# First projection of a four-stage transformer kernel: rotating even and odd dimensions held on the same partitions

## The chip, the cores and the metric

The program runs on one core of one Trainium2 chip, in one launch. The metric is device time in microseconds from the first to the last instruction of the program, as the runtime reports it; smaller is better. All sizes are fixed, and all tensors are float32 in HBM.

## The reference, cut to what matters

The reference is a stack of two transformer layers over 4 batches of 1024 tokens with 256 features. The first layer is attention with 16 heads of 16 dimensions and rotary positions, then a feed-forward block on half of the tokens; the second is another attention, with a geometric bias, and a mixture of 8 experts. Only the beginning of the first attention is touched by the change:

```python
q = (x @ wq).reshape(B, T, H, D)                  # H = 16, D = 16
lat = x @ w_down                                  # 256 -> 128
k = (lat @ wk_up).reshape(B, T, H, D)
v = (lat @ wv_up).reshape(B, T, H, D)
x1, x2 = x[..., 0::2], x[..., 1::2]               # rotation of q and of k
out = jnp.stack([x1 * c - x2 * s, x1 * s + x2 * c], axis=-1).reshape(x.shape)
scores = jnp.einsum('bqhd,bkhd->bhqk', q, k) * scale
```

Here c and s are the cosine and sine of the position times a frequency that depends on the pair of dimensions. The scores are a sum over the dimensions, so the order in which the dimensions of a head stand is free, as long as q and k have the same.

## The kernel before, in words

The program has six stages, one after the other, with a barrier of all engines between them: projections of layer 0, attention of layer 0, the feed-forward block on half of the tokens, projections of layer 1, attention of layer 1, the experts. The change lies in `projections`, which serves both layers, and in the arrangement of the weights on the host (`lay_out`). It changes the branch for layer 0; the branch for layer 1 keeps its values.

The stage works on one batch of 1024 tokens at a time, in a hardware loop of four turns. Features lie on the partitions and tokens along the free axis, in two blocks of 512. `jobs` (built by `proj_jobs`) is the list of PSUM results of one batch, and every engine walks through this same list in its order. A job fills one of four PSUM banks (`bank[:, r % 4]`), and PE waits with job r until the bank of job r - 4 is emptied. For layer 0 the list is: two blocks of latents (`lat`, emptied by ScalarE), then for each half `c` of the features q and k, each in two blocks, and for each block two jobs: the projection and the "swapped" projection, then eight value jobs (`v`, emptied by ScalarE). The swapped one uses a second weight matrix (`wqs`, `wks`) in which every even column changes places with its odd neighbour, since the rotation needs both members of a pair on the same partition.

VectorE multiplies the projection by the cosine and the swapped projection by the signed sine (L377), both straight from PSUM into the buffer `rt`, and adds the two products (L383) into `full_piece(i)`, one of two buffers. A "piece" is one such result of 128 partitions and 512 tokens; there are eight in a batch. Then ScalarE writes the high part of the piece, rounded to a shorter float, into `nat` (`split_high`, L277), and GpSimd writes what is left of it, the low part (L245), also into `nat`. VectorE may fill a buffer `full_piece(i)` only after GpSimd is done with piece i - 2.

SyncE stores the pieces from `nat` to the scratch tensor `qk_parts` in HBM. It does so after every second piece (`NST` = 4 times a batch), each time with two DMAs of 64 partitions (L214), and after the last value job it stores the values to `v_parts` (L219). ScalarE waits, before it overwrites a part of `nat`, until this part has been stored for the batch before. At the end of a batch PE transposes the next batch's tokens (`transpose_tokens`), ScalarE copies them to `xT`, and GpSimd issues the load of the tokens after that. The stage ends when SyncE has seen all stores land.

Within `projections`, the even and odd members of a pair stand side by side in a head, four heads interleaved: row 4 x dimension + head of a group of 64.

## Time and profile before

| | us |
|---|---|
| median of 3 runs | 2439.8 (2431.82 to 2447.58) |
| profiled execution, its own time | 2448.24 |
| its span, first to last instruction | 2446.6 |
| PE busy | 1983.0 (81%) |
| VectorE (DVE) busy | 1320.5 (54%) |
| ScalarE (ACT) busy | 1012.0 (41%) |
| GpSimd (POOL) busy | 492.3 (20%) |

The profile is one execution. PE is the matmul engine and PEld its loading of weights, SP is SyncE. L383 is line 383 of the kernel. In a row in order of time the columns are: start, length, engine, line, operation, output <- inputs, shapes, number of instructions merged into the row, and in brackets the time that the engine had been idle before and what it waited for. In a row of a stretch the columns are: the stretch and its length, the busy time of PE, PEld, DVE, ACT and POOL with the number of instructions in brackets, the granted clock of PE as a share of 2.4 GHz, the mean busy share of the 16 DMA engines, and GB/s. In a row of a group by line: the busy time in total, the mean of one in ns, the idle time before them and what ended it. In a row of durations: shortest, median and longest in ns, the first and the last start in us. The first projection stage runs from the start of the span to 161.46 us.

### The profile page before, as it was taken

The page shows a single profiled execution, that of the slowest core. Times are in us where ns is not written, and L with a number is a line of the kernel's source. Part 1 is how long each engine was busy: PE and PEld are TensorE (multiplying, and loading weights), DVE is VectorE, ACT ScalarE, POOL GpSimd, SP SyncE. Part 2 cuts the span into 40 slices and gives each one's busy share as a digit, 9 for nine tenths or more (in the row PEclk, how much of TensorE's full clock was granted, in tenths as well). Part 3 has the DMA queues.
Part 4 walks back from the last instruction along what each step waited for, and adds up shares of the span by engine and source line. Part 5 has one row for each costly group of instructions (what it writes and reads, how often), then busy time and mean ns, then how long its engine had stood idle before and what let it go on. Part 6 is the DMA issues. An engine that isn't in the chain of part 4 may idle for free. (4 is left out here: it accounts for less than half of the span.)

```text
span 2446.6 us, 31178 instructions
## 1 busy us (share of the span) xinstructions
PE 1983.0 (81%) x11090; PEld 1344.8 (55%) x11090; DVE 1320.5 (54%) x2086; ACT 1012.0 (41%) x2122; POOL 492.3 (20%) x441
## 2 busy tenths in 40 slices
PE   7947999999986687748755999999999464999990
PEld 3424565555643576645533556565554263888880
DVE  3546777767762566654544776766664251222225
ACT  2312766666663444314220665666666210111111
POOL 2330001001011443223230211312223216000005
PEclk9976999999998788878975999999999756999995
DMA  6777332333300211025768343353340244656534
GB/s 186 201 196 129 71 70 53 79 81 88 78 22 22 88 43 43 26 70 179 239 197 144 64 81 80 67 120 73 83 89 19 91 152 147 200 187 199 190 126 142
DMA packets 156622, 269.88 MB, mean 110 GB/s; under 512 B 16865, under 2 KB 95617, under 8 KB 156513
## 3 DMA queue, kind: packets, MB, share of 16 engines
q1 hardware_dynamic: 143168, 235.53, 36.1%
q0 software_dynamic: 7632, 24.91, 3.3%
q10 hardware_dynamic: 5712, 8.00, 1.7%
q8 instruction: 67, 1.10, 0.2%
q14 instruction: 43, 0.34, 0.1%
HBM read 176.10 MB, written 89.67 MB: 109 GB/s over the span
## 5 line engine op out<-in xcount | busy, mean ns | idle before, releaser
L769 ACT ACTIVATE at_probs<-at_bank 128x512 f32<-128x512 f32 (+3 forms) x1536 | 695.0, 493 | 474.5 <-PE at_bank L925 453.5
L814 DVE TENSOR_REDUCE at_mx<-at_bank 128x2 f32<-128x1024 f32 (+3 forms) x640 | 695.8, 1115 | 249.8 <-PE at_bank L885 151.2
L925 PE MATMUL at_bank<-at_qst,at_kst 128*128 128x512 f32 (+3 forms) x1536 | 528.5, 393 | 44.8 <-DMA at_qst<-at_sh 31.3
L885 PE MATMUL at_bank<-at_kst,at_qst 126*128 126x512 f32 (+3 forms) x1536 | 422.8, 374 | 87.2 <-DMA at_qst<-at_page 33.0
L925 PEld LDWEIGHTS at_bank<-at_qst,at_kst 128*128 128x128 f32 x1536 | 272.0, 190 | 321.7 <-ACT at_probs L769 254.0
L885 PEld LDWEIGHTS at_bank<-at_kst,at_qst 126*128 126x128 f32 x1536 | 265.8, 201 | 150.3 <-issue 64.3
L940 PE MATMUL at_bank<-at_probs,at_vaug 128*32 128x512 f32 (+3 forms) x3072 | 328.7, 500 | 0.7
L722 POOL TENSOR_SCALAR at_xr<-at_xr,at_mv,at_rstd 128x256 f32<-128x256 f32 x64 | 77.1, 1217 | 589.4 <-DVE at_rstd L802 589.4
L736 POOL TENSOR_SCALAR_AFFINE_SELECT at_probs<-at_probs 128x512 f32<-128x512 f32 x128 | 81.2, 634 | 505.2 <-ACT at_probs L769 505.2
L1370 ACT ACTIVATE moe_hid<-moe_bank,moe_small 128x256 f32<-128x256 f32 x92 | 38.6, 471 | 338.1 <-PE moe_bank L1563 338.1
L1563 PE MATMUL moe_bank<-moe_xsT,moe_w 128*128 128x256 f32 x736 | 165.4, 384 | 1.2 <-DVE moe_xsT L1472 1.2
L1574 PE MATMUL moe_bank<-moe_w,moe_hid 128*128 128x256 f32 x736 | 162.7, 379 | 0.0
L1563 PEld LDWEIGHTS moe_bank<-moe_xsT,moe_w 128*128 128x128 f32 x736 | 141.7, 193 | 21.3 <-DVE moe_xsT L1472 1.6
L1574 PEld LDWEIGHTS moe_bank<-moe_w,moe_hid 128*128 128x128 f32 x736 | 138.1, 190 | 17.9
L1189 PE MATMUL mod_bank<-mod_w2p,mod_hidp 128*128 128x256 f32 x768 | 103.7, 300 | 32.5 <-DVE mod_z L1133 32.5
L1174 PE MATMUL mod_bank<-mod_xTp,mod_w1p 128*128 128x512 f32 x384 | 97.8, 418 | 29.8 <-ACT mod_gelu L1073 22.5
L1189 PEld LDWEIGHTS mod_bank<-mod_w2p,mod_hidp 128*128 128x128 f32 x768 | 102.0, 209 | 33.6 <-DVE mod_z L1133 33.3
L1050 POOL TENSOR_TENSOR mod_hidp<-mod_gelu,mod_hidp 128x512 fp32r<-128x512 f32 x64 | 85.8, 1365 | 163.3 <-ACT mod_hidp L1078 162.3
L940 PEld LDWEIGHTS at_bank<-at_probs,at_vaug 128*32 128x32 f32 x3072 | 60.9, 108 | 94.9 <-issue 43.2
L245 POOL TENSOR_TENSOR pj_nat<-pj_rt,pj_nat 128x512 fp32r<-128x512 f32 x64 | 86.8, 1361 | 129.3 <-ACT pj_nat L277 129.0
L1480 DVE TENSOR_SCALAR moe_hid<-moe_bank,moe_small 128x256 f32<-128x256 f32 x92 | 40.3, 480 | 124.0 <-PE moe_bank L1563 124.0
L1174 PEld LDWEIGHTS mod_bank<-mod_xTp,mod_w1p 128*128 128x128 f32 x384 | 77.4, 204 | 48.6 <-ACT mod_gelu L1073 23.8
(181 smaller groups left out, 1922.2 us busy)
## 6 DMA issues: line engine op xcount, KB each, us to landing
qk_parts<-pj_nat SPq DMA_DIRECT2D x64, 512.0 KB, 5.5
moe_w<-e_w1T SPq DMA_DIRECT2D x23, 1024.0 KB, 5.5
moe_w<-e_w2T SPq DMA_DIRECT2D x23, 1024.0 KB, 5.5
v_parts<-pj_values SPq DMA_DIRECT2D x8, 2048.0 KB, 9.7
at_qst<-qk_parts SPq DMA_DIRECT2D x64, 256.0 KB
at_kst<-qk_parts SPq DMA_DIRECT2D x64, 256.0 KB
at_vaug<-v_parts SPq DMA_DIRECT2D x26, 512.0 KB, 6.6
pj_xin<-x POOLq DMA_DIRECT2D x10, 1024.0 KB, 10.1
```

The source lines that it names most:

```text
L245: nc.gpsimd.tensor_tensor(out=nat[:, m + 1, c, n * BLK:(n + 1) * BLK], in0=full_piece(i), in1=nat[:, m, c, n * BLK:(n + 1) * BLK].bitcast( ...
L736: nc.gpsimd.affine_select(out=part, in_=part, pattern=[[0, HG], [1, P]], compare_op=ALU.is_ge, fill=zero, base=0, channel_multiplier=-1).t ...
L769: nc.scalar.activation(probs[:, s % 3, j, off:], bank[:, e % 3, off:], ACT.Exp, scale=SCALE).then_inc(s_ex, 1)
L814: nc.vector.tensor_reduce(out=into, in_=src[:, :, 0:nj * w].rearrange("p b (n w) -> p b n w", n=nj), axis=AX.X, op=ALU.max).then_inc(s_rd, 1)
L885: ins = nc.tensor.matmul(dst[:, par, a * w:a * w + w], qst[G % NBUF][0:RMAX, j, qt * P:(qt + 1) * P], kst[G % NBUF][0:RMAX, j, c * BLK:c * ...
L925: nc.tensor.matmul(bank[:, e % 3, off:], kst[G % NBUF][:, j, kt * P:(kt + 1) * P], qst[G % NBUF][:, j, qb * BLK + off:(qb + 1) * BLK], sta ...
L940: ins = nc.tensor.matmul(bank[32 * j:32 * j + 32, 3, off:], vaug[:, G % NBUF, kt, j, :], probs[:, s % 3, j, off:], start=(kt == 0), stop=( ...
L1050: nc.gpsimd.tensor_tensor(out=hidp[:, 1, q // FC, q % FC, :], in0=gelu[:, q % 4, :], in1=hidp[:, 0, q // FC, q % FC, :].bitcast(F32), op=A ...
L1174: ins = nc.tensor.matmul(bank[:, q % 4, :], w1p[:, pw, kc, f * P:(f + 1) * P], xTp[:, px, kc, n * BLK:(n + 1) * BLK], start=(kc == 0 and ( ...
L1189: ins = nc.tensor.matmul(update_bank(t), hidp[:, px, t // 4, f, (t % 4) * P:(t % 4 + 1) * P], w2p[:, pw, f, :], start=(f == 0 and (px, pw) ...
L1563: ins = nc.tensor.matmul(hidden_bank(f), w1[i][:, kc, f * P:(f + 1) * P], xsT[i][:, kc, :], start=(kc == 0), stop=(kc == DC - 1))
L1574: ins = nc.tensor.matmul(bank[:, 6 + i, n * D:(n + 1) * D], hid[i][:, f, n * P:(n + 1) * P], w2[i][:, f, :], start=(f == 0), stop=(f == FC ...
```

## The change

For layer 0, the columns of the q and k weights are ordered on the host so that half `c` = 0 of the result holds all even dimensions and half `c` = 1 all odd ones; the members of a pair then stand on the same partition number of two PSUM banks. The swapped weights, their loads and their jobs are gone. A job fills one bank as before, and VectorE multiplies it by the cosine and by the sine into a new buffer `turned` (two sets of four products). After the job of the odd half it forms two pieces, back to back: cosine product of even minus sine product of odd, and cosine product of odd plus sine product of even. The job order becomes all of q, then all of k, and within each the block outside and the half inside; `piece_of` maps the number of a piece to its place. The stores are made in two lots a batch in place of four, after the fourth and after the eighth piece (`NST`, `PER`), each with eight DMAs of 32 partitions, as one group's rows now lie on 32 partitions of each half. The stage of layer 1 keeps its four lots of two DMAs and its order. The cosine and sine tables have no sign any more. The attention stage, with its loads, is not touched by the diff.

```diff
--- before.py
+++ after.py
@@ -113,10 +113,10 @@
     if layer == 0:
         for n in range(NBLK):
             jobs.append(("lat", n, 0, "act"))
-        for c in range(DC):
-            for kind in ("q", "k"):
-                for n in range(NBLK):
-                    jobs += [(kind, n, c, "dve"), (kind + "_swapped", n, c, "dve")]
+        for kind in ("q", "k"):
+            for n in range(NBLK):
+                for c in range(DC):
+                    jobs.append((kind, n, c, "dve"))
         for t in range(TT):
             jobs.append(("v", t, 0, "act"))
     else:
@@ -143,14 +143,16 @@
         NPJ_ACT = sum(j[3] == "act" for j in jobs)
         NPJ_DVE = sum(j[3] == "dve" for j in jobs)
         NNAT = 2 * NBLK * DC
-        NST = NNAT // NBLK
+        NST = 2 if layer == 0 else 4
+        PER = NNAT // NST
 
 
         if layer == 0:
-            wq = S.sb("wq", [P, DC, D]); wqs = S.sb("wqs", [P, DC, D])
-            wd = S.sb("wd", [P, DC, P]); wk = S.sb("wk", [P, D]); wks = S.sb("wks", [P, D]); wv = S.sb("wv", [P, D])
+            wq = S.sb("wq", [P, DC, D])
+            wd = S.sb("wd", [P, DC, P]); wk = S.sb("wk", [P, D]); wv = S.sb("wv", [P, D])
+            turned = S.sb("turned", [P, 2, 4, BLK])
             rope = S.sb("rope", [P, 2, T])
-            rt = S.sb("rt", [P, 3, 2, BLK])
+            rt = S.sb("rt", [P, 1, 2, BLK])
             lat = S.sb("lat", [P, T])
         else:
             wqkv = S.sb("wqkv", [P, DC, 3 * D]); w12 = S.sb("w12", [P, DC, P])
@@ -178,17 +180,21 @@
         block = S.block()
 
         def full_piece(i):
-            return rt[:, 2 if layer == 0 else 0, i % 2, :]
-
-        NW = 8 if layer == 0 else 7
+            return rt[:, 0, i % 2, :]
+
+        def piece_of(i):
+
+            return (i % 2, 2 * (i // 4), i // 2 % 2) if layer == 0 else (i // 4, 2 * (i // 2 % 2), i % 2)
+
+        NW = 6 if layer == 0 else 7
         NLINE = 17
-        QKS, LNS = 16 * 2, 16
+        QKS, LNS = (16 * DC * NG if layer == 0 else 16 * 2), 16
 
         @block.sync
         def _(sp):
             if layer == 0:
-                pairs = [(wq, W["L0_wq"].rearrange("(c p) n -> p c n", p=P)), (wqs, W["L0_wqs"].rearrange("(c p) n -> p c n", p=P)),
-                         (wd, W["L0_wd"].rearrange("(c p) n -> p c n", p=P)), (wk, W["L0_wk"]), (wks, W["L0_wks"]),
+                pairs = [(wq, W["L0_wq"].rearrange("(c p) n -> p c n", p=P)), 
+                         (wd, W["L0_wd"].rearrange("(c p) n -> p c n", p=P)), (wk, W["L0_wk"]),
                          (wv, W["L0_wv"]), (rope, W["rope"].rearrange("k p t -> p k t"))]
             else:
                 pairs = [(w12, W["L1_w12"].rearrange("(c p) n -> p c n", p=P)), (wqkv, W["L1_wqkv"].rearrange("(c p) n -> p c n", p=P)),
@@ -207,11 +213,18 @@
             with sp.Fori(0, NBATCH) as b:
                 for i in range(NST):
 
-                    c, m = i // 2, 2 * (i % 2)
-                    sp.wait_ge(s_nat, b * NNAT + (i + 1) * NBLK)
-                    for g2 in range(2):
-                        src = nat[64 * g2:64 * g2 + 64, m:m + 2, c, :].bitcast(F32)
-                        sp.dma_start(qk_d[b, i % 2, 2 * c + g2].rearrange("m p t -> p m t"), src).then_inc(s_qkd[i], 16)
+                    sp.wait_ge(s_nat, b * NNAT + (i + 1) * PER)
+                    if layer == 0:
+                        for c in range(DC):
+                            for g in range(NG):
+                                src = nat[32 * g:32 * g + 32, 2 * i:2 * i + 2, c, :].bitcast(F32)
+                                dst = qk_d[b, i, g, :, 32 * c:32 * c + 32, :].rearrange("m p t -> p m t")
+                                sp.dma_start(dst, src).then_inc(s_qkd[i], 16)
+                    else:
+                        c, m = i // 2, 2 * (i % 2)
+                        for g2 in range(2):
+                            src = nat[64 * g2:64 * g2 + 64, m:m + 2, c, :].bitcast(F32)
+                            sp.dma_start(qk_d[b, i % 2, 2 * c + g2].rearrange("m p t -> p m t"), src).then_inc(s_qkd[i], 16)
                 if layer == 0:
                     sp.wait_ge(s_pa, b * NPJ_ACT + NPJ_ACT)
                 else:
@@ -236,15 +249,11 @@
             def batch(b, following):
                 hold(pool, s_tr, b * 4 + 4, s_passed_pool)
                 load_tokens(following)
-                i = 0
-                for c in range(DC):
-                    for m in (0, 2):
-                        for n in range(NBLK):
-
-                            pool.wait_ge(s_hi, b * NNAT + i + 1)
-                            nc.gpsimd.tensor_tensor(out=nat[:, m + 1, c, n * BLK:(n + 1) * BLK], in0=full_piece(i),
-                                                    in1=nat[:, m, c, n * BLK:(n + 1) * BLK].bitcast(F32), op=ALU.subtract).then_inc(s_nat, 1)
-                            i += 1
+                for i in range(NNAT):
+                    c, m, n = piece_of(i)
+                    pool.wait_ge(s_hi, b * NNAT + i + 1)
+                    nc.gpsimd.tensor_tensor(out=nat[:, m + 1, c, n * BLK:(n + 1) * BLK], in0=full_piece(i),
+                                            in1=nat[:, m, c, n * BLK:(n + 1) * BLK].bitcast(F32), op=ALU.subtract).then_inc(s_nat, 1)
 
             load_tokens(0)
             nc.gpsimd.memset(values[:, :, :, :, 16:32], 0.0).then_inc(s_init, 1)
@@ -270,16 +279,17 @@
 
                 def split_high(i):
 
-                    c, m, n = i // 4, 2 * (i // 2 % 2), i % 2
-                    if n == 0:
-                        act.wait_ge(s_qkd[i // NBLK], b * QKS + QKS)
+                    c, m, n = piece_of(i)
+                    if i % PER == 0:
+                        act.wait_ge(s_qkd[i // PER], b * QKS + QKS)
                     act.wait_ge(s_full, b * NNAT + i + 1)
                     nc.scalar.copy(nat[:, m, c, n * BLK:(n + 1) * BLK], full_piece(i)).then_inc(s_hi, 1)
 
                 for r, (kind, i0, i1, eng) in enumerate(jobs):
-                    if layer == 0 and kind.endswith("swapped"):
-                        split_high(piece)
-                        piece += 1
+                    if layer == 0 and kind in ("q", "k") and i1 == DC - 1:
+                        for _ in range(DC):
+                            split_high(piece)
+                            piece += 1
                     if eng == "dve":
                         continue
                     act.wait_ge(s_pj, b * NPJ + r + 1)
@@ -372,17 +382,18 @@
                         lines()
                     dve.wait_ge(s_pj, b * NPJ + r + 1)
                     src = bank[:, r % 4, :]
-                    if kind in ("q", "k", "q_swapped", "k_swapped"):
-                        w = int(kind.endswith("swapped"))
-                        nc.vector.tensor_tensor(out=rt[:, w, piece % 2, :], in0=src, in1=rope[:, w, i0 * BLK:(i0 + 1) * BLK],
-                                                op=ALU.mult).then_inc(s_pd, 1)
-                        if w:
-                            if piece >= 2:
-                                dve.wait_ge(s_nat, b * NNAT + piece - 1)
+                    if kind in ("q", "k"):
+                        blk = slice(i0 * BLK, (i0 + 1) * BLK)
+                        prod = turned[:, piece // 2 % 2]
+                        nc.vector.tensor_tensor(out=prod[:, i1, :], in0=src, in1=rope[:, 0, blk], op=ALU.mult)
+                        nc.vector.tensor_tensor(out=prod[:, 2 + i1, :], in0=src, in1=rope[:, 1, blk], op=ALU.mult).then_inc(s_pd, 1)
+                        if i1 == DC - 1:
                             dve.wait_ge(s_pd, b * NPJ_DVE + nd + 1)
-                            nc.vector.tensor_tensor(out=full_piece(piece), in0=rt[:, 0, piece % 2, :], in1=rt[:, 1, piece % 2, :],
-                                                    op=ALU.add).then_inc(s_full, 1)
-                            piece += 1
+                            for x, y, op in ((prod[:, 0, :], prod[:, 3, :], ALU.subtract), (prod[:, 1, :], prod[:, 2, :], ALU.add)):
+                                if piece >= 2:
+                                    dve.wait_ge(s_nat, b * NNAT + piece - 1)
+                                nc.vector.tensor_tensor(out=full_piece(piece), in0=x, in1=y, op=op).then_inc(s_full, 1)
+                                piece += 1
                     elif kind == "v":
                         if i0 == 0:
                             dve.wait_ge(s_vd, b * 16 + 16)
@@ -446,16 +457,15 @@
                         for n in range(4):
                             tok = slice((4 * i0 + n) * P, (4 * i0 + n + 1) * P)
                             ins = all_k(dst[:, n * P:(n + 1) * P], [(xT[:, kc, tok], w12[:, kc, :]) for kc in range(DC)])
-                    elif kind in ("q", "q_swapped", "k", "k_swapped") and (layer == 1 or kind[0] == "q"):
+                    elif kind in ("q", "k") and (layer == 1 or kind == "q"):
                         if layer == 0:
-                            w, o0 = (wq if kind == "q" else wqs), i1 * P
+                            w, o0 = wq, i1 * P
                         else:
                             w, o0 = wqkv, i1 * P + (D if kind == "k" else 0)
                         ins = all_k(dst, [(w[:, kc, o0:o0 + P], xT[:, kc, blk]) for kc in range(DC)])
-                    elif kind in ("k", "k_swapped"):
+                    elif kind == "k":
                         pe.wait_ge(s_pa, b * NPJ_ACT + lat_done[i0])
-                        w = wk if kind == "k" else wks
-                        ins = all_k(dst, [(w[:, i1 * P:(i1 + 1) * P], lat[:, blk])])
+                        ins = all_k(dst, [(wk[:, i1 * P:(i1 + 1) * P], lat[:, blk])])
                     elif kind == "v":
                         tok = slice(i0 * P, (i0 + 1) * P)
                         if layer == 0:
@@ -1611,16 +1621,15 @@
         return v.reshape(NE, -1, P).transpose(0, 2, 1)
 
     small = cont(np.concatenate([by_features(a["L1_ffn_b1"]), by_features(a["L1_ffn_ln_g"]), by_features(a["L1_ffn_ln_b"])], axis=2))
-    swap = np.arange(D) ^ 1
     r = np.arange(P)
     by_dim = np.arange(D).reshape(NG, HG, DH).transpose(0, 2, 1).reshape(D)
     both = np.concatenate([by_dim, D + by_dim, np.arange(2 * D, 3 * D)])
     wq, wk, bqkv = a["L0_attn_wq"], a["L0_attn_wk_up"], a["L1_attn_bqkv"]
     inv = 1.0 / 10000.0 ** (np.arange(0, DH, 2, dtype=np.float32) / DH)
     ang = np.outer(np.arange(T, dtype=np.float32), inv)
-    cos = np.cos(ang).astype(np.float32).T[(r % DH) // 2]
-    sin = np.sin(ang).astype(np.float32).T[(r % DH) // 2]
-    sin = np.where((r % 2 == 0)[:, None], -sin, sin)
+    cos = np.cos(ang).astype(np.float32).T[r % (HG * DH // 2) // HG]
+    sin = np.sin(ang).astype(np.float32).T[r % (HG * DH // 2) // HG]
+    halves = np.arange(D).reshape(NG, HG, DH // 2, 2).transpose(3, 0, 2, 1).reshape(D)
     k, q = np.meshgrid(np.arange(P), np.arange(P), indexing="ij")
     big = np.float32(-3e38)
     tile, late = np.arange(T) // P == np.arange(TT)[:, None], np.arange(T) % P >= P // 2
@@ -1629,8 +1638,8 @@
     pages[2 * TT:3 * TT] = (tile & ~late).astype(np.float32) * np.float32(-2.0 ** 100)
     return {
         "x": cont(a["L0_attn_x"]),
-        "L0_wq": cont(wq[:, by_dim]), "L0_wqs": cont(wq[:, swap][:, by_dim]), "L0_wd": cont(a["L0_attn_w_down"]),
-        "L0_wk": cont(wk[:, by_dim]), "L0_wks": cont(wk[:, swap][:, by_dim]), "L0_wv": cont(a["L0_attn_wv_up"]),
+        "L0_wq": cont(wq[:, halves]), "L0_wd": cont(a["L0_attn_w_down"]),
+        "L0_wk": cont(wk[:, halves]), "L0_wv": cont(a["L0_attn_wv_up"]),
         "L0_wo": cont(a["L0_attn_wo"]),
         "L1_wqkv": cont(a["L1_attn_Wqkv"][:, both]), "L1_bqk": cont(bqkv[both][0:2 * D].reshape(4, P).T), "L1_bv": cont(bqkv[2 * D:]),
         "L1_w12": cont(np.concatenate([a["L1_attn_W1p"], a["L1_attn_W2p"]], axis=1)),
@@ -1640,7 +1649,7 @@
         "e_cT": cont(a["L1_ffn_centroids"].T), "e_small": small,
         "e_w1T": cont(a["L1_ffn_w1"].transpose(0, 2, 1)), 
         "e_w2T": cont(a["L1_ffn_w2"].transpose(0, 2, 1)), "e_b2": cont(a["L1_ffn_b2"]),
-        "rope": cont(np.stack([cos, sin]).astype(np.float32)[:, by_dim[0:P]]),
+        "rope": np.stack([cos, sin]).astype(np.float32),
 
         "before": np.concatenate([np.ones((P, T - P), np.float32), (q < k).astype(np.float32)], axis=1),
         "upper": (k < q).astype(np.float32),
```

## Rows read from the trace of the kernel before

**Rows 1.** Busy time in stretches, first projection stage, batches 2 and 4.

```profile
51.00:84.00 33.00, 31.07 (x86) 15.81 (x86) 18.71 (x24) 9.52 (x20) 10.69 (x9) 0.95 0.80 222
...
117.00:150.00 33.00, 30.24 (x91) 15.20 (x90) 18.67 (x24) 10.77 (x23) 11.03 (x9) 1.00 0.80 223
```

**Rows 2.** Order of time, last batch of the stage and its end.

```profile
123.71 0.69 DVE L377 TENSOR_TENSOR pj_rt<-pj_bank,pj_rope 128x512 f32<-128x512 f32 x1 [11.01 <-PE pj_bank L423]
...
146.39 1.27 POOL L245 TENSOR_TENSOR pj_nat<-pj_rt,pj_nat 128x512 fp32r<-128x512 f32 x1 [1.28 <-ACT pj_nat L277]
...
149.49 1.50 SPq L219 DMA_DIRECT2D v_parts<-pj_values  x1
161.46 0.36 SPq L664 DMA_DIRECT2D at_ident<-ident  x1
```

**Rows 3.** Order of time, batch 1 and the start of batch 2.

```profile
23.20 0.69 DVE L377 TENSOR_TENSOR pj_rt<-pj_bank,pj_rope 128x512 f32<-128x512 f32 x1 [23.20 <-PE pj_bank L423]
...
24.92 0.69 DVE L377 TENSOR_TENSOR pj_rt<-pj_bank,pj_rope 128x512 f32<-128x512 f32 x1 [1.02 <-PE pj_bank L423]
...
32.24 1.27 DVE L377 TENSOR_TENSOR pj_rt<-pj_bank,pj_rope 128x512 f32<-128x512 f32 x2
...
33.05 1.27 POOL L245 TENSOR_TENSOR pj_nat<-pj_rt,pj_nat 128x512 fp32r<-128x512 f32 x1 [1.28 <-ACT pj_nat L277]
...
33.55 1.31 DVE L383 TENSOR_TENSOR pj_rt<-pj_rt 128x512 f32<-128x512 f32 x1
...
34.79 1.28 DVE L377 TENSOR_TENSOR pj_rt<-pj_bank,pj_rope 128x512 f32<-128x512 f32 x2
...
43.85 1.31 DVE L383 TENSOR_TENSOR pj_rt<-pj_rt 128x512 f32<-128x512 f32 x1
...
56.17 0.69 DVE L377 TENSOR_TENSOR pj_rt<-pj_bank,pj_rope 128x512 f32<-128x512 f32 x1 [11.00 <-PE pj_bank L423]
```

**Rows 4.** Groups by line, first projection stage.

```profile
L377 DVE TENSOR_TENSOR pj_rt<-pj_bank,pj_rope 128x512 f32<-128x512 f32 x64 | 42.1, 683 | 69.8 <-PE pj_bank L423 69.8
...
L383 DVE TENSOR_TENSOR pj_rt<-pj_rt 128x512 f32<-128x512 f32 x32 | 34.5, 1079 | 1.1
L423 PE MATMUL pj_bank<-pj_xT,pj_wqs 128*128 128x512 f32 x64 | 30.1, 592 | 0.0
```

**Rows 5.** Durations of single lines, the add and the store.

```profile
L383 DVE TENSOR_TENSOR pj_rt<-pj_rt x32: 691/1309/1319, 25.6 to 144.3; 128x512 f32<-128x512 f32 x32
...
L214 SPq DMA_DIRECT2D qk_parts<-pj_nat x32: 602/603/777, 32.0 to 148.6; - x32
```

**Rows 6.** Order of time, the start of the program.

```profile
1.85 0.46 SPq L201 DMA_DIRECT2D pj_wqs<-L_wqs  x1
...
13.40 3.67 PE L412 MATMUL pj_bank<-pj_ident,pj_xin 128*128 128x128 f32 x16 [13.40 <-DMA pj_rope<-rope]
```

**Rows 7.** Order of time on PE, value matmuls and transposes.

```profile
46.14 1.99 PE L423 MATMUL pj_bank<-pj_wv,pj_lat 128*128 128x256 f32 x8 [1.57 <-ACT pj_values L292]
...
79.11 3.60 PE L423 MATMUL pj_bank<-pj_wv,pj_lat 128*128 128x256 f32 x8 [1.57 <-ACT pj_values L292]
...
82.55 1.91 PE L412 MATMUL pj_bank<-pj_ident,pj_xin 128*128 128x128 f32 x16
...
1101.11 3.68 PE L412 MATMUL pj_bank<-pj_ident,pj_xin 128*128 128x128 f32 x16 [22.67 <-DMA pj_jsign<-jsign]
```

**Rows 8.** Busy time in a stretch at the second projection stage's start.

```profile
1108.00:1110.00 2.00, 2.00 (x12) 2.00 (x12) 0.00 (x0) 0.65 (x2) 0.00 (x0) 0.55 0.97 360
```

**Rows 9.** Busy time in stretches with stores or loads.

```profile
33.00:38.00 5.00, 5.00 (x13) 2.16 (x12) 4.93 (x6) 1.18 (x2) 2.54 (x2) 1.00 0.88 210
...
154.00:159.00 5.00, 0.00 (x0) 0.00 (x0) 0.00 (x0) 0.00 (x0) 0.00 (x0) 0.51 0.98 387
165.00:180.00 15.00, 0.00 (x0) 0.00 (x0) 8.48 (x4) 0.00 (x0) 6.88 (x2) 0.50 0.89 117
1120.00:1134.00 14.00, 10.36 (x36) 6.57 (x35) 6.73 (x14) 5.42 (x9) 6.33 (x5) 1.00 0.98 293
```

## What was predicted, before the changed kernel was run

> **What bounds the kernel now.** The page gives a span of 2446.6 us with PE busy 81%, but its chain of waits follows only the last stage, so it says nothing of the stage that is changed. I therefore read the busy time in stretches of the first projection stage, then its order of time, then the groups by line, then the DMA stretches. The stage runs from 0 to 161.46 us [rows 2], 6.6% of the span. Per batch PE is busy 30 of 33 us and DVE 18.7 [rows 1], which looks as if PE set the pace. The order of time says otherwise. Within a batch I count from the first rotation multiply, t0 (23.20 in batch 1, 56.17 in batch 2, so 33.0 us a batch) [rows 3]. The last add of batch 1 ends at 43.85 + 1.31 = 45.16, that is t0 + 22.0. The other 11.0 us are the handover to the next batch (cast, value copies, transposes, latents): the last row of [rows 3] shows DVE idle for 11.00 us. In the 22.0 us DVE has 16 multiplies and 8 adds. In the steady part a piece takes 2.55 us: two multiplies in 1.27 and one add of 1.31 (32.24, 33.55, 34.79 [rows 3]). The add takes 0.69 where GpSimd is silent and 1.31 in most cases [rows 5]; the GpSimd subtraction starts at 33.05 and ends at 34.32, across the start of that add at 33.55, which ends 0.54 after it. The multiplies, which read a PSUM bank, do not stretch (0.68 in the mean, [rows 4]). So **DVE sets the pace in the 22.0 us, partly through GpSimd**, and PE runs ahead until it waits for banks.
>
> **The change, part by part.**
>
> PE: 8 of 16 q/k banks per batch go (4 of q, 4 of k). The 64 matmuls of the swapped q columns are 30.1 us busy [rows 4], but nearly all of this lies beside DVE. A q bank still comes every 1.72 us (23.20 to 24.92 [rows 3]), two in 3.44, less than DVE will need for a pair. Worth nothing by itself.
>
> DVE: the count stays, 16 multiplies and 8 adds or subtractions per batch. What moves is the order: 4 multiplies, then 2 combinations back to back. First pair: the second bank is there at t0 + 1.72, two multiplies 1.27, two combinations about 1.35, so t0 + 4.4. Then three pairs of 4 x 0.64 + 2 x 0.66 + 0.1 of waits = 4.0. Is GpSimd out of the way? A piece's subtraction starts 0.73 after the piece is full (t0 + 22.0 = 145.67 for batch 4, GpSimd at 146.39 [rows 2]): cast and hand-over. The second combination ends 0.64 after the first, just before that. The two subtractions then take 2 x 1.27 and end 3.3 after the first combination; the next pair's combinations start 3.2 to 3.3 after it. So the adds go back to 0.69 or lose 0.1. Last combination at t0 + 16.4 instead of 22.0: **5.6 us per batch**, of which 8 x (1.08 - 0.67) = 3.3 is the shorter add (1.08 in the mean, [rows 4]) and 2.3 is DVE idle time (1.02 before 24.92, [rows 3]) that bigger lots per bank fill. Three periods: **-16.8**.
>
> The waits that the change adds or moves: each combination waits for the subtraction of the piece two before it. The first of a pair needs one that ended 1.3 earlier or more; the second comes 0.6 later than the first and needs one that ends just as the pair starts. Behind a late one stand DVE's next multiplies, then PE's bank; slack is about 0.5. The ScalarE cast waits for the stored pieces of the batch before in two lots, not four: the second lot is stored by about t0 + 33 even at the slow rate below, and the cast that asks for it is that of the next batch's third pair, t0 + 27.4 + 11.7: no wait.
>
> Start: two loads of SP's queue go (0.46 of issue each [rows 6], and 0.39 MB); PE waits to 13.40 for the last load, rope [rows 6]. **-0.9** (0 if the token load by POOL lands last, -1.2 by bytes).
>
> Clock: PE's work between t0 + 8.6 and t0 + 17.4 shrinks to four value banks of 0.43, and PE rests in between. In this trace eight value matmuls took 1.99 us in batch 1 and 3.60 in batch 2 after a rest of the same 1.57 us [rows 7]: the granted clock had gone from 2.4 to 1.2 GHz, once in four batches. I take it that it now falls in each: + 1.6 in each of three handovers, less the one that before paid: **+3.2**. Lower bound: it never falls, -1.6. Upper bound: when the second projection stage begins, the clock stays at 1.2 GHz from 1101.11 into the stretch 1108 to 1110 (mean 0.55) [rows 7, 8]; 8.8 us of this would slow values, transposes (3.68, against 1.91 for the same 16 at full clock [rows 7]) and a little of the latents, 3.9 each, less 1.6: +10.1. I take the low price, as batch 2 is the nearest row.
>
> Stores: 16 of 256 KB per batch instead of 8 of 512 KB, in two lots; same 4.19 MB. SP issues cost 0.60 each [rows 5]: 4.8 us more per batch, in which only the value store waits behind. Before, the tail is: last subtraction ends 147.66; 1.05 MB at 210 GB/s (5.0 us) and the 2.10 MB of values at 387 (5.4) [rows 9], so 158.3 with 0.2 for the wait; the stage ends at 161.46, so 3.2 us are fixed. End: t0 + 37.75 [rows 2]. After: the fourth subtraction ends at t0 + 11.0, the eighth at t0 + 19.0. If stores run at 210 GB/s without a gap: 11.2 + 20.0 + 5.4 + 3.2 = t0 + 39.8. If at 293, as where they stand densely in the second projection stage [rows 9]: 19.2 + 7.2 + 5.4 + 3.2 = t0 + 35.0. Middle 37.4: **-0.35** (-2.75 to +2.05).
>
> The sum: -0.9 - 16.8 + 3.2 - 0.35 = **-14.8 us**. The profiled execution took 2448.2 (span 2446.6 and 1.6 around it): 2433.4. The median of the three runs is 8.4 lower, 2439.8 (2431.8 to 2447.6): **2425.0**. Layer 1's projection keeps its order, the attention reads the same layout; nothing else changes. The words "stack loads in halves" have no line in the diff; what is halved is the number of store lots.
>
> A store of 32 partitions and 256 KB has no row. Over all batches the DMAs alone end at 22.3 + 11.2 + 4q + 4 x 5.4 + 3 x 2.7 + 3.2 = 66.4 + 4q, with q the time of 4.19 MB (2.7 for a token load at 387). At 210 GB/s this is 146.4, the same as my sum (161.5 - 14.8): DMA becomes a near second bound. The Trainium skill, "SBUF — State Buffer", section "Door 1: The DMA port swizzle", gives 189 GB/s for partitions 0 to 31 where 0 to 63 give 196, and "DMA: Bandwidth & Descriptors", "Rules for kernel authors", asks for 128 partitions and 1 MiB per DMA, which speaks against this edit. By 189, q is 22.2, the end 155.2 and the sum an estimate of -6.3; the trace has 210 for 64 partitions, a little above the page's 196, and no row for 32, so the measured rates stand in the sum.
>
> **The rivals.**
> (a) *Stores become the bound, slower than before.* Place: SP's queue, and through the cast's wait the whole batch. The only 32-partition transfers in the trace, the loads that open the attention, run at 117 GB/s with the engines 89% busy [rows 9]. At 117, q = 35.8, end 209.6: +48, 2488. It decides below 176 GB/s (4q = 161.5 - 66.4). Against it: those loads have rows of 2 KB and half of them 16 partitions, the stores keep rows of 4 KB. 0.06.
> (b) *The adds stay long.* If each pair's second combination meets GpSimd, 0.6 more per pair, 2.4 per batch: -14.8 + 7.2 = -7.6, 2432. The margin of 0.1 speaks for it. 0.12.
> (c) *The clock stays low longer*, +10.1 instead of +3.2: -7.9, 2432. 0.12.
> (d) *Stores somewhat slower, not a failure.* Half way between 210 GB/s and the 176 of (a), 193, q is 21.7, the end 153.3: -8, 2432. 0.08. The rule of the pages named above is this case.
> (e) *No fall of the clock, dense stores*: -0.9 - 16.8 - 1.6 - 2.75 = -22, 2418. For it: three of four batches kept 2.4 GHz. 0.12.
> (f) *PE's removed work was the bound.* Then a batch would lose its 8 banks, 4 of 1.72 and 4 of half of that (half the matmuls), 10.3 us, three times: 14 more than my sum, 2411. Against it: DVE has no idle time in the steady part. 0.03.
>
> **How the numbers follow.** My case 0.42, the rivals 0.53, 0.05 for what I don't see. A measurement of this kernel can tell about 1%, 24.4 us. The range runs from (e) with 3 us of spread of the median, 2415, to (b), (c) and (d) with 7, 2439; out of it lie (a), (f) and half of the unseen, and some spread. Faster by over 1% (under 2415.4): (f), a share of (e) and noise, 0.11. Slower (over 2464): (a) and a little, 0.07.
>
> **What would show it.** The adds' median at 0.69 and first multiply to last combination 16.4; the period of first multiplies 27.4, or 29.0 with the clock; the granted clock in the handovers; GB/s under the stores, and the stage's end near 147. Wrong would be: an add median of 1.3; casts released by a DMA; stores landing well after 6 us a lot; a time changed outside the first 161 us.

## The result: 14 us less, and the profile after

The changed kernel takes **2428.8 us** in the median of 12 runs (2421.0 to 2434.3), the kernel before 2442.8 in 12 runs (2431.8 to 2450.5). The ratio is 0.9944, 95% interval 0.9928 to 0.996: 14.0 us less, where 14.8 was forecast. By the interval the change lies between 9.8 and 17.6 us: small, but not nothing. The profiled execution took 2426.1 us. Its totals:

```profile
span 2424.5 us, 30957 instructions
PE 1954.1 (81%) x10994; PEld 1333.2 (55%) x10994; DVE 1306.1 (54%) x2086; ACT 1011.9 (42%) x2122; POOL 490.2 (20%) x441
```

The busy shares are nearly those of before, so they explain nothing. The order of time does. First DVE in the first projection stage, the opening multiply of each batch, with the idle time before it in brackets:

```profile
22.38 0.69 DVE L388 TENSOR_TENSOR pj_turned<-pj_bank,pj_rope 128x512 f32<-128x512 f32 x1 [22.38 <-PE pj_bank L434]
51.11 0.69 DVE L388 TENSOR_TENSOR pj_turned<-pj_bank,pj_rope 128x512 f32<-128x512 f32 x1 [12.97 <-PE pj_bank L434]
80.70 0.69 DVE L388 TENSOR_TENSOR pj_turned<-pj_bank,pj_rope 128x512 f32<-128x512 f32 x1 [13.83 <-PE pj_bank L434]
109.28 0.69 DVE L388 TENSOR_TENSOR pj_turned<-pj_bank,pj_rope 128x512 f32<-128x512 f32 x1 [12.83 <-PE pj_bank L434]
```

The starts are 28.73, 29.59 and 28.58 apart, where [rows 3] has 33.0. Of 28.73, 12.97 is the idle handover, so the stretch from t0 to the last combination is 15.76 (21.96 before). The three periods sum to 86.9 instead of 100.5: 13.6 saved. The combinations over the whole stage (shortest, median and longest in ns), then three engines around the third pair of batch 1:

```profile
L395 DVE TENSOR_TENSOR pj_rt<-pj_turned x32: 683/688/693, 25.4 to 124.4; 128x512 f32<-128x512 f32 x32
```

```profile
33.04 1.29 DVE L395 TENSOR_TENSOR pj_rt<-pj_turned 128x512 f32<-128x512 f32 x2
33.77 1.22 ACT L286 CAST pj_nat<-pj_rt 128x512 fp32r<-128x512 f32 x2 [2.59 <-DVE pj_rt L395]
34.46 2.49 POOL L255 TENSOR_TENSOR pj_nat<-pj_rt,pj_nat 128x512 fp32r<-128x512 f32 x2 [1.31 <-ACT pj_nat L286]
36.85 1.29 DVE L395 TENSOR_TENSOR pj_rt<-pj_turned 128x512 f32<-128x512 f32 x2
```

None of 32 combinations is long; before, the median was 1.31 [rows 5]. Two of them end at 34.33, GpSimd starts at 34.46 and ends at 36.95, and the next two start at 36.85. The pair repeats every 3.81 us. Its combinations end 0.13 before GpSimd starts; the first of the next pair starts 0.10 before GpSimd is done and still isn't lengthened. The ScalarE casts (L286) waited for VectorE alone, never for a DMA.

What was given back is the clock of the matmul engine. TensorE's rows between batches:

```profile
39.12 3.78 PE L434 MATMUL pj_bank<-pj_wv,pj_lat 128*128 128x256 f32 x8 [1.12 <-ACT pj_values L302]
...
61.70 0.70 PE L434 MATMUL pj_bank<-pj_wv,pj_lat 128*128 128x256 f32 x2 [0.49 <-DVE pj_turned L389]
64.31 2.42 PE L434 MATMUL pj_bank<-pj_wv,pj_lat 128*128 128x256 f32 x4 [1.91 <-DVE pj_turned L389]
71.42 3.10 PE L423 MATMUL pj_bank<-pj_ident,pj_xin 128*128 128x128 f32 x16
```

The same eight value matmuls took 1.99 and the sixteen transposes 1.91 at 2.4 GHz [rows 7]; here both handovers run partly at 1.2 GHz, after value banks (x2) that come with rests of 0.49 and 1.91 ahead of them, since DVE holds the banks. Busy time by stretch (PE, PE's loads, DVE, ACT, POOL, then granted clock, DMA share, GB/s):

```profile
45.00:72.00 27.00, 21.97 (x51) 10.90 (x52) 14.92 (x24) 9.20 (x20) 10.90 (x9) 0.84 0.85 256
38.00:43.00 5.00, 3.88 (x11) 3.06 (x11) 0.14 (x1) 3.07 (x10) 2.49 (x2) 0.50 0.93 258
128.00:135.00 7.00, 4.62 (x21) 3.92 (x19) 0.00 (x0) 3.37 (x7) 0.00 (x0) 0.72 1.00 269
137.00:142.00 5.00, 0.00 (x0) 0.00 (x0) 0.00 (x0) 0.00 (x0) 0.00 (x0) 0.50 0.98 386
```

The second row is the first handover: clock 0.50 throughout, that is 1.2 GHz. The last two are the end of the stage: the remaining stores at 269 GB/s, the values at 386. SP's queue gives the last value store and the first load of the attention:

```profile
135.21 0.39 SPq L232 DMA_DIRECT2D v_parts<-pj_values  x1
144.52 0.36 SPq L674 DMA_DIRECT2D at_ident<-ident  x1
```

The stage ends at 144.52, t0 + 35.24 (t0 + 37.75 before). So its 16.9 us are: start 0.8, periods 13.6, end 2.5. The remaining 5.2 us between the two spans lie in later stages, with differences of both signs (the attention is 1.9 shorter, the feed-forward stage 3.4 longer, the rest 6.6 shorter). In the eleven profiled executions of this study the rest of the span, all behind this stage, varies from 2266 to 2286 us in no order that follows the edits. I therefore read the stage from traces and the total from medians. The medians fell 2.9 less than the stage, but the stage's 16.9 lies within the interval of the total, so this may be noise.

### The profile page after: what moved, and what is told of

It is laid out like the page before. It is cut to its first block and busy times, and to the rows that moved or that the text cites. A ratio compares the mean times of both kernels' runs of the same rounds, so it can differ in the third digit from the quotient of the medians.

```text
span 2424.5 us, 30957 instructions
## 1 busy us (share of the span) xinstructions
PE 1954.1 (81%) x10994; PEld 1333.2 (55%) x10994; DVE 1306.1 (54%) x2086; ACT 1011.9 (42%) x2122; POOL 490.2 (20%) x441
```

## The experiments

The theory: short adds, PE's work removed, and a clock price in the handover. Each has a kernel; the stage's end in one profiled execution is the measure, 161.46 before, 144.52 after. The ratios are to the kernel before. The diffs are shortened, in places to words.

### Two by two, with the swapped jobs kept

```diff
 # before, rt with 5 product buffers instead of 3
-    if w:
-        ... add for this piece
-        piece += 1
+    if w:
+        piece += 1
+        if piece % 2 == 0:
+            ... both adds, back to back
```

> The kernel before, with its adds made two by two: four multiplies, then two adds back to back, as the changed kernel does, but all swapped jobs stay. One part of the change alone: the order on VectorE. My theory (the shorter add is what the order gives, but two banks of q per piece cost PE 3.44 us, so PE takes over as the bound): adds at 0.69 instead of 1.31, and yet the stretch from first multiply to last add stays at 21 to 22 us, since PE needs 4 x 3.44 + 4 x 1.72 = 20.6; the first stage ends at 159 to 162 (161.5 before), ratio to the kernel before 0.998 to 1.001. Rival 1 (the order alone brings the gain, PE's removed work is worth nothing, as the prediction had it): stretch 16.4, stage end about 146, ratio 0.994. Rival 2 (the adds stay long for another reason than GpSimd): add median 1.3.

Ratio 1.0017 (0.9993 to 1.0041). The adds by line, and then DVE's rows of the second half of batch 1 and the start of batch 2:

```profile
L386 DVE TENSOR_TENSOR pj_rt<-pj_rt x32: 682/689/694, 29.0 to 140.9; 128x512 f32<-128x512 f32 x32
```

```profile
36.84 0.69 DVE L377 TENSOR_TENSOR pj_rt<-pj_bank,pj_rope 128x512 f32<-128x512 f32 x1 [1.02 <-PE pj_bank L425]
38.56 0.69 DVE L377 TENSOR_TENSOR pj_rt<-pj_bank,pj_rope 128x512 f32<-128x512 f32 x1 [1.02 <-PE pj_bank L425]
55.49 0.69 DVE L377 TENSOR_TENSOR pj_rt<-pj_bank,pj_rope 128x512 f32<-128x512 f32 x1 [11.01 <-PE pj_bank L425]
```

Every add is short, and yet the stretch is 21.37, only 0.6 less. DVE now waits up to 1.02 for a q bank, as one comes only every 1.72. Eight q banks take 13.8, and the four pieces of k, at DVE's pace of 1.9, about 7.6 more, together the stretch. **With short adds alone PE takes over as the bound.** The stage ends at 158.21, 3.25 earlier. Of this, 1.8 is the stretch in three periods; another 1.6 isn't the order's doing, since all three handovers are 11.01 here, where the execution of the kernel before had one of 12.61 at the lower clock. The ratio doesn't show the 3.25, and is even a little above 1; no run explains that.

### The swapped jobs removed, the old order kept

```diff
 # before
-    jobs += [(kind, n, c, "dve"), (kind + "_swapped", n, c, "dve")]
+    jobs.append((kind, n, c, "dve"))
...
+    for w in range(2):        # both multiplies read the one bank
```

> The kernel before without its swapped jobs: both multiplies of a piece read the same bank, an add follows every two multiplies, and the stores are those of before. It leaves out the swapped projections, so the rotation is made with the wrong partner. The other part of the change alone: PE's work. My theory (VectorE with GpSimd sets the pace): the add stays at 1.31, a piece at 2.55, the stretch at 20.5 to 22 us (the first two pieces come sooner), and the clock of PE falls in the handovers, so the stage ends at 158 to 164, ratio 0.998 to 1.001. Rival (PE's removed 10.3 us a batch were the bound): stretch 12 to 16, stage end below 150, ratio 0.994 or less.

It leaves out the swapped projections. Ratio 0.9988 (0.9961 to 1.0015). The combinations by line, then PE and DVE in order of time:

```profile
L384 DVE TENSOR_TENSOR pj_rt<-pj_rt x32: 691/1308/1316, 27.3 to 143.5; 128x512 f32<-128x512 f32 x32
```

```profile
18.50 5.69 PE L424 MATMUL pj_bank<-pj_xT,pj_wd 128*128 128x512 f32 x8 [0.68 <-ACT pj_xT L263]
46.73 3.52 PE L424 MATMUL pj_bank<-pj_wv,pj_lat 128*128 128x256 f32 x8 [1.04 <-ACT pj_values L292]
58.28 1.29 DVE L377 TENSOR_TENSOR pj_rt<-pj_bank,pj_rope 128x512 f32<-128x512 f32 x2 [12.53 <-PE pj_bank L424]
```

The stretch is 19.81, 2.15 less: eight pieces at 2.48 (two multiplies and one long add) with no gap. The handovers rise to 12.53, 13.36 and 13.77, in sum 5.0 above before. The first batch starts 2.7 later: PE starts at 14.15 instead of 13.40, and the eight first latents take 5.69 instead of 3.70, so mostly at 1.2 GHz. That lies ahead of every removed job, so it isn't the edit's doing. Four stretches of -2.15, +5.0 and +2.7 make -0.9; the stage ends at 160.33, 1.1 earlier. So PE's work removed gives 2.15 per batch, 8.6 in all, and the clock in the handovers takes 5.0 of it back. Short adds alone give 0.6 and PE alone 2.15, both together 6.2: each part uncovers the other's bound.

### The second combination of a pair put off

```diff
-    for x, y, op in (subtract pair, add pair): wait; combine; piece += 1
+    combine(piece, ..., ALU.subtract)
+    late = (piece + 1, ..., ALU.add)   # run behind the next pair's first two multiplies
```

> The changed kernel, with the second combination of every pair put off until two multiplies of the next pair are done. PE's work, the loads and the stores are those of the changed kernel; only the place of four of eight combinations moves. My theory (a combination whose start meets a GpSimd subtraction waits for its end): combinations at 1.2 to 1.3 us in the median, a pair at 4.6 to 5.1 us instead of 3.81, the stretch at 19 to 22 us instead of 15.8, the stage's end 9 to 18 us later than the changed kernel's 144.5, ratio to the kernel before 0.997 to 1.001. Rival (the gain comes from PE's removed work; the combinations' place does not matter): combinations at 0.69, stretch 15.8 to 16.5, stage end 144 to 147, ratio 0.994.

Ratio 1.0006 (0.9982 to 1.003). The combinations by line, then DVE and GpSimd in batch 1:

```profile
L383 DVE TENSOR_TENSOR pj_rt<-pj_turned x32: 678/1219/1431, 25.4 to 138.7; 128x512 f32<-128x512 f32 x32
```

```profile
32.32 1.42 DVE L383 TENSOR_TENSOR pj_rt<-pj_turned 128x512 f32<-128x512 f32 x1
35.06 1.22 DVE L383 TENSOR_TENSOR pj_rt<-pj_turned 128x512 f32<-128x512 f32 x1
31.93 1.26 POOL L255 TENSOR_TENSOR pj_nat<-pj_rt,pj_nat 128x512 fp32r<-128x512 f32 x1 [1.28 <-ACT pj_nat L286]
34.46 1.26 POOL L255 TENSOR_TENSOR pj_nat<-pj_rt,pj_nat 128x512 fp32r<-128x512 f32 x1 [1.28 <-ACT pj_nat L286]
```

GpSimd runs from 31.93 to 33.19; the combination that starts within it, at 32.32, ends at 33.74, 0.55 after GpSimd. The next, from 35.06, ends at 36.28, 0.56 after GpSimd's 35.72. It isn't slowed in proportion; it stands until GpSimd is done and then takes most of its own 0.69. The Trainium skill, "SBUF — State Buffer", section "SBUF: two separate sides", says so: of a DVE operation with two SBUF inputs and a GpSimd operation that reads SBUF, whichever starts first holds the shared ports for its whole length, and the other is blocked. These rows agree. They also fit the changed kernel, where a combination starts at 36.85 and GpSimd ends at 36.95: 0.55 later is 37.50, and the combination, 0.69 long, ends at 37.54 anyway.

The stretch is 19.6 and the stage ends at 158.61. Same jobs, same stores, same number of operations as after, and 14.1 us of the 16.9 are gone. **Without the pair order the change gives little**, and as the first experiment showed, the pair order gives little without PE's removed work.

### Work for PE in its rests

```diff
+    filler = {10: 1, 11: 1, 12: 2, 13: 1, 14: 2} if layer == 0 else {}
     for r, (kind, i0, i1, eng) in enumerate(jobs):
+        for _ in range(filler.get(r, 0)):
+            all_k(bank[:, 4, :], [(wk[:, 0:P], lat[:, 0:BLK])])   # overwritten later
```

> The changed kernel with seven extra pairs of matmuls per batch, whose result nobody reads, put ahead of the value jobs 1 to 5, where PE otherwise rests. Theory (the handover grew from 11.0 to 12.8 to 13.0 us since the granted clock is at 1.2 GHz when the last four value banks are filled): the clock stays at 2.4 GHz, eight value matmuls take 2.0 us instead of 3.78, the handover is 11.0 to 11.3, the period 27.0 to 27.3 instead of 29.0, stage end 4 to 6 us earlier than 144.5, ratio 0.991 to 0.993. Rival (the longer handover is not the clock, but ScalarE and PE taking turns over the banks): value matmuls 3.8, period 28.7 to 29.1, ratio 0.994.

Ratio 0.9936 (0.9914 to 0.9957). PE's and DVE's rows, as above:

```profile
66.34 1.99 PE L434 MATMUL pj_bank<-pj_wv,pj_lat 128*128 128x256 f32 x8
68.17 1.91 PE L423 MATMUL pj_bank<-pj_ident,pj_xin 128*128 128x128 f32 x16
49.59 0.69 DVE L388 TENSOR_TENSOR pj_turned<-pj_bank,pj_rope 128x512 f32<-128x512 f32 x1 [11.01 <-PE pj_bank L434]
76.36 0.69 DVE L388 TENSOR_TENSOR pj_turned<-pj_bank,pj_rope 128x512 f32<-128x512 f32 x1 [11.01 <-PE pj_bank L434]
```

More work, less time: values 1.99 instead of 3.78, transposes 1.91 instead of 3.10, each handover 11.01, the period 26.78. The stage ends at 138.76, 5.8 before the changed kernel: the handovers give 2.0, 2.8 and 1.8, and a start and a tail 0.4 later each take some back. The handover is back at the 11.01 of the kernel before, so the clock explains all of its growth. The intervals of the two ratios overlap, so the total's share isn't shown; its median lies 16 us below before, where the stage has 22.7.

### Stores of 64 partitions, and two lots in the kernel before

```diff
 # e5: after, 512 KB stores again
-    for g in range(NG): src = nat[32 * g:32 * g + 32, ...]
+    for g2 in range(2): src = nat[64 * g2:64 * g2 + 64, ...]
 # e6: before, four stores a lot
+    if layer == 1 or i % 2 == 0:
         sp.wait_ge(s_nat, ...)
```

> The changed kernel with its stores in DMAs of 64 partitions and 512 KB, four a lot, in place of eight of 32 partitions and 256 KB; lots and bytes are the same. The rows go to the places of the old layout, so the attention reads them in the wrong order. Theory (the rate of the stores comes from their standing densely in a lot, not from their shape): about 260 GB/s under the stores, stage end 143 to 146. Rival 1 (stores of 32 partitions are the faster shape): 210 GB/s, tail longer by 3 to 5 us, stage end 147 to 150. Rival 2 (small DMAs cost, as the pages say): wide ones faster, stage end 140 to 142.

> The kernel before with its stores in two lots a batch instead of four, each lot after four pieces; shapes and bytes are those of before. The store part of the change alone. Theory (dense stores run at about 260 GB/s, and nothing waits for them but the tail): period 33.0 as before; the last lot of 2.10 MB takes 8 us instead of the last 1.05 MB's 5, so the stage ends 2 to 4 us later, at 163.5 to 165.5. Rival 1 (210 GB/s also for dense ones): 5 us later or more, 166.5. Rival 2 (the lots are free): 161 to 162.

The first stores rows in an order that the attention doesn't expect. Each was executed once, in 2426.6 and 2433.1 us, so only their stages are compared. Stretches of the wide stores under the changed kernel:

```profile
38.00:46.00 8.00, 6.88 (x26) 5.11 (x24) 0.86 (x2) 5.22 (x13) 2.49 (x2) 0.57 0.99 298
129.00:134.00 5.00, 3.10 (x20) 2.53 (x18) 0.00 (x0) 2.94 (x7) 0.00 (x0) 0.89 0.99 302
```

And of the kernel before with two lots:

```profile
149.00:157.00 8.00, 2.76 (x19) 2.27 (x18) 0.00 (x0) 2.80 (x6) 0.00 (x0) 0.93 0.99 260
```

And the same stretches as the first two in the changed kernel:

```profile
38.00:46.00 8.00, 6.05 (x26) 4.94 (x26) 0.14 (x1) 5.44 (x14) 2.92 (x3) 0.68 0.96 268
129.00:134.00 5.00, 3.62 (x18) 3.10 (x17) 0.00 (x0) 2.98 (x6) 0.00 (x0) 0.71 0.96 271
```

Wide stores run at 298 and 302 where narrow ones run at 268 and 271, and yet end the stage at 144.47 (t0 + 34.55) against 144.52 (t0 + 35.24): at most 0.7 us for the shape, in one execution each. (The three handovers with wide stores, 13.38, 12.54 and 13.62, sum to 39.5, the changed kernel's to 39.6: the price of the clock repeats.) The kernel before had 210 GB/s for the same wide stores [rows 9], but there a lot of 1.05 MB is ready only every two pieces, 5.1 us, which is 206 GB/s: that rate was what VectorE delivered, at 88% busy engines, not a limit measured on the stores. With two lots it is 260. The end of that stretch may hold some of the values, whose store is issued at 153.30, so how much density by itself gives isn't shown. Still the kernel before loses 4.0 by two lots: the stage ends at 165.22, and its tail grows from t0 + 37.75 to t0 + 41.7, as 2.10 MB instead of 1.05 wait for the last piece, 1.05 MB more in 4.0 us. This shows what the changed kernel's tail is made of: its last stretch is 6.2 shorter and its tail only 2.5, so the stores in two lots give back 3.7, nearly what they cost the kernel before. The Trainium skill, "SBUF — State Buffer", section "Door 1: The DMA port swizzle", has 189 and 196 GB/s for a DMA of 32 and of 64 partitions: the sign agrees, but here stores of all four groups of partitions are queued together, and the levels are 268 and 298. The forecast's estimate by 189 had set the figure for one DMA against a queue of them.

### The value jobs put between the pairs

```diff
-    q, k jobs, then v0 .. v7
+    q00 q01 v0 v1 q10 q11 k00 v2 v3 k01 k10 v4 v5 k11 v6 v7
 # and the value store ahead of the second lot
```

> The changed kernel with another job order: the value jobs stand between the q and k jobs (two after q01, two after k00, two after k10, two at the end) and the values are stored ahead of the second lot of q/k stores. Nothing is left out. Theory A (the handover is on the path, and the DMA queue is not a bound at the 260 GB/s that the changed kernel's stores reach): handover 8 to 9 us instead of 12.9, period 24 to 25.5, the stage's end 12 to 18 us earlier than 144.5, at 127 to 133, ratio to the kernel before 0.986 to 0.990. Theory B (as the prediction had it, the DMAs are a near second bound: 4.19 MB of stores, 2.1 of values and 1.05 of tokens per batch keep the queue full): handover shorter, but casts or value copies then wait for stores, or the tail grows by as much; stage end 140 to 146, ratio 0.993 to 0.995.

Ratio 0.9912 (0.9886 to 0.9937). PE's latents, then the windows at the end:

```profile
42.55 3.70 PE L433 MATMUL pj_bank<-pj_xT,pj_wd 128*128 128x512 f32 x8 [2.88 <-ACT pj_xT L271]
67.54 5.40 PE L433 MATMUL pj_bank<-pj_xT,pj_wd 128*128 128x512 f32 x8 [2.88 <-ACT pj_xT L271]
```

```profile
101.00:137.00 36.00, 14.66 (x53) 8.28 (x51) 15.07 (x24) 9.01 (x20) 10.05 (x9) 0.80 0.82 270
```

Nothing is left out. The handovers are 8.66, 10.35 and 10.35 with a stretch of 16.33, so 25.0 to 26.7 a batch. The stage ends at 136.93, between what the two theories gave. The eight latents took 3.70 once and 5.40 twice: the clock is paid again, in another place. The tail is still t0 + 35.55. In its 36 us DMA moves 270 GB/s at 82% busy, and from the fourth piece on 6.3 MB must still go out, however the values are placed. So the stores should bound the tail; the four lots below test it.

### The same with filler, and then four lots

```diff
 # e8: e4 and
+    filler = {16: 1} if layer == 0 else {}
+    ... and two pairs of matmuls once all banks of the batch are emptied
 # e9: e8 and
-    NST = 2 if layer == 0 else 4
+    NST = 4          # stores of 32 partitions and 512 columns, 128 KB
```

> The kernel of e4_values_between with extra matmuls that nobody reads where its PE rests in the handover: one pair ahead of value job 6, and two pairs after the batch's banks are empty, while ScalarE copies the transposed tokens. Theory (the handover of 10.35 in two of three batches of e4, against 8.66 in the first, is the clock, since its eight latent matmuls took 5.40 us after a rest of 2.88): clock at 2.4 GHz, latents 3.7, all three handovers 8.6 to 8.7, stage end 3 to 3.5 us earlier than e4's 136.9, ratio 0.988 to 0.991. Rival 1 (DMAs hold the stage: the stores run at 270 to 300 GB/s with the engines over 90% busy): handovers shorter, but casts or copies wait for stores and the end stays at 136 to 137. Rival 2 (the latents waited for something else): handovers as in e4.

> The kernel of e8 with the pieces stored in four lots a batch, each after a pair of pieces (one block of 512 tokens of q or of k), in eight DMAs of 32 partitions and 128 KB with rows of 2 KB instead of 4 KB; the values are stored ahead of the last lot. Bytes are the same, DMAs twice as many. Theory (the tail is the time of what is still to be stored when the last pieces are done, and the queue's free time between 20 and 34 us is lost): the lots start 3.8 us sooner, the last lot is half as large, stage end 3 to 5 us earlier than e8, near 129. Rival (32 DMAs a batch at 0.6 to 0.9 us of SP each are 19 to 28 us, more than the period of 25, and rows of 2 KB move slower): the SP queue becomes the bound, casts wait for stores, stage end 135 to 145, ratio no better than e8.

Ratios 0.9889 (0.9858 to 0.992) and 0.9883 (0.985 to 0.9916). The first one's latents, handover and load of DMA:

```profile
69.15 3.70 PE L433 MATMUL pj_bank<-pj_xT,pj_wd 128*128 128x512 f32 x8
49.60 0.69 DVE L387 TENSOR_TENSOR pj_turned<-pj_bank,pj_rope 128x512 f32<-128x512 f32 x1 [8.66 <-PE pj_bank L433]
```

```profile
48.00:73.00 25.00, 22.50 (x71) 11.65 (x70) 15.08 (x24) 10.29 (x23) 10.85 (x9) 1.00 0.92 294
```

The clock is 1.00, all handovers are 8.66, two batches take 25.0, PE is at 90% and DMA at 92%. The stage ends at 135.78, 1.15 before the kernel without filler: the handovers give 3.4, but 1.6 are lost at the start, where the first latents took 6.01 instead of 3.70, and 0.5 in the third batch, where a cast waits for stores:

```profile
87.08 1.14 ACT L285 CAST pj_nat<-pj_rt 128x512 fp32r<-128x512 f32 x2 [2.56 <-DMA qk_parts<-pj_nat]
```

So the DMAs begin to hold the stage, as the first rival said. The kernel with four lots, its stores (issue durations) and its last stretch:

```profile
L225 SPq DMA_DIRECT2D qk_parts<-pj_nat x128: 315/316/1579, 32.0 to 128.4; - x128
```

```profile
120.00:130.00 10.00, 0.00 (x0) 0.00 (x0) 0.00 (x0) 0.00 (x0) 0.00 (x0) 0.70 0.97 336
```

In the last 10 us nothing computes, and DMA, with stores and values together, moves 336 GB/s. Storing from the second piece on shortens the tail from t0 + 35.69 to t0 + 31.6, 4.1 us, about what two lots had cost the kernel before; the stage ends at **131.69**. **The tail is bound by what is left to store.** The ratio can't be told from the one before it; the stage ends show the step. In the median of 4 runs this kernel takes 2412.8 against 2440.1 before: 1.2% less, and its interval lies below that of the changed kernel.

## Why the prediction was right, and where not

- *The bound.* "DVE sets the pace in the 22.0 us, partly through GpSimd" held in part: putting the second combination off cost 14.1 of the 16.9 us. But PE's q banks stood right behind: with short adds alone they hold the stretch at 21.4.
- *The stretch*, forecast 16.4, was 15.76. The step was the pair at 4.0: it is 3.81. The four multiplies with the wait behind them take 2.60 where 2.66 was forecast, the two combinations 1.21 and not 1.32. Over three periods the stretch gave 1.8 us more than forecast, the first mis-sized term.
- *The adds*, forecast back at 0.69 or losing 0.1 on a margin of 0.1: 0.688, with 0.13 to spare ahead of GpSimd and an overlap of 0.10 behind it that costs nothing. Rival (b) had a real place, as the put-off combination shows, but did not come.
- *The clock*, forecast +3.2 as 1.6 a handover, was +6.6 less the 1.6 that before paid: 12.97 + 13.83 + 12.83 against 11.00 + 12.61 + 11.01, that is **+5.0**. The mechanism was right in each of three handovers; the price was too low, as the values took 3.78 and not 3.60, and the transposes up to 3.10 where the forecast had left them at 1.91. It went a quarter of the way to rival (c), and rival (e), no fall of the clock, did not come. It cancels against the shorter stretch, by luck: -16.8 + 3.2 and -18.6 + 5.0 are both -13.6.
- *"Worth nothing by itself"*, of PE's removed banks, **failed**. Alone they give 2.15 a batch in the stretch, and without their removal the short adds give 0.6. The working had counted 3.3 for shorter adds as if PE let them through. It held two q banks in 3.44 against a pair of pieces on VectorE; that is right once the swapped banks are gone, but with them a pair of q needs four banks, 6.9 us against 3.81. That is the gain which it put at nothing, and rival (f) was right to this extent.
- *The stores*, forecast -0.35 as the middle of -2.75 and +2.05, were **-2.5**, near the dense end. Of the 2.15 by which this is off, 0.6 is the shorter stretch of the last batch, whose last subtraction ends at t0 + 18.4 and not 19.0. The rest was mis-sized because 210 GB/s was the rate at which VectorE delivered in the kernel before; the changed kernel's stores ran at 258 to 271. "DMA becomes a near second bound" held for the later kernels: 0.92 busy, and one cast that waited for it. Rivals (a) and (d), the slow stores, did not come.
- *The start*, -0.9, was -0.8. *The end of the stage*, near 147, was 144.52: 2.1 earlier, the store term. The stage gave 16.9, and the total's -14.0 stands nearer to the forecast of -14.8 than that: with an interval from -17.6 to -9.8 this closeness is luck.

## What to carry to other kernels

Where an operation's median is twice its minimum, look for what runs beside it on GpSimd, and let the operations with two SBUF inputs stand in one block that ends before GpSimd starts. Price two edits of a change together: a shorter step is worth nothing until the work beside it is shorter too (0.6 and 2.15 us alone, 6.2 together). And when work is taken from PE, look at the granted clock of the next stretch; a few needless matmuls in the rests can be cheaper than the clock that their absence costs (a handover of 12.8 to 13.8 against 11.0).

## What the hardware showed beyond the forecast

- The fall to 1.2 GHz hits whatever comes next: with value jobs last it was values and transposes (3.78 and up to 3.10 against 1.99 and 1.91), with value jobs between it was the latents (5.40 against 3.70).
- SP's issue of a store is no constant. It took 0.60 in the median of the kernel before [rows 5], 0.32 for stores of 128 KB with single ones up to 1.58, and this in the changed kernel, by line:

```profile
L222 SPq DMA_DIRECT2D qk_parts<-pj_nat x64: 315/773/1242, 33.3 to 134.0; - x64
```

Its 16 issues of a batch take 14.7 to 15.2 us, where the forecast had 9.6. At the end of the stage the DMA engines were busy all the while (1.00), so no cost of it shows.

- Stores of 256 and 512 KB reach 258 to 302 GB/s where many are queued; the 210 of [rows 9] was the pace at which they were delivered.
- At the start of the program the clock differs between executions whatever the edit: the eight first latents took 3.70 in eight of the eleven profiled executions, and 5.69, 6.01 and 5.90 in the others (without the swapped jobs, with values and filler, with four lots). No run shows why.
